# Stacked score operands of a cross-attention kernel: placed by DMA instead of by permutation matmuls

### What does this kernel compute?

```python
q = (x @ wq + bq).reshape(B, Sq, H, D).transpose(0, 2, 1, 3)
k = (y @ wk + bk).reshape(B, -1, H, D).transpose(0, 2, 1, 3)
scores = jnp.einsum('bhqd,bhkd->bhqk', q, k) / jnp.sqrt(D)   # D = 8, H = 16
attn = jax.nn.softmax(scores, axis=-1)
...
x = x + attention(layernorm(x), ctx)
x = x + moe_ffn(layernorm(x))
```

### Which lines change?

The placement matrices and the step "place_q" go. q_hi and q_lo get two buffers, by batch parity. SyncE now walks through `ORDER`: at step "q" it waits for q_hi, issues eight transfers of 32 rows of 512 floats inside SBUF (two quads for each group), waits for q_lo and issues four. From batch 2 on, four transfers of zeros first clear the quad of the row maxima, after the exponentials of the batch two before. GpSimd clears all of q_st at the start. Each group's score matmuls wait for all of that group's transfers. Stores of the output keep their place in the order, on the same queue.

```diff
 ORDER:
-            norm0 ctx_rep0 k0 k1 k2 moments1 k_bd0 xt0 k3 q0 place_q0 norm1 place_q0 k_bd1
-            place_q0*2 sq0 ctx_rep1 sq0*2 ctx_rep2 sq0*3 xt1 sq0*2 v0 q1 sq0 k_bd2 sq0*2 place_q1
-            sq0*2 place_q1 sq0*3 place_max0 place_q1 v1 sq1 ctx_rep3 place_q1 sq1*2 x_bo0 max0 v2 v3
+            norm0 ctx_rep0 k0 k1 k2 moments1 k_bd0 xt0 k3 q0  norm1  k_bd1
+             sq0 ctx_rep1 sq0*2 ctx_rep2 sq0*3 xt1 sq0*2 v0 q1 sq0 k_bd2 sq0*2 
+            sq0*2  sq0*3 place_max0  v1 sq1 ctx_rep3  sq1*2 x_bo0 max0 v2 v3
...
-            comb1 st2 place_q3*4 sq3 weigh2 unit1 sq3*3 den_copy2 sq3 down1 unit1 sq3*3 den2 down1
+            comb1 st2  sq3 weigh2 unit1 sq3*3 den_copy2 sq3 down1 unit1 sq3*3 den2 down1
 sync:
+            for kind, b, g in PLAN:
+                if kind == "q":
+                    if b == 0:
+                        sp.wait_ge(q_st_zeroed, 1)
+                    if b == 2:
+                        sp.wait_ge(zeros_ready, 1)
+                    if b >= 2:
+                        sp.wait_ge(exp_done, (b - 1) * NJ * G)
+                        for gr in range(G):
+                            sp.dma_start(q_st[QUAD * gr:QUAD * (gr + 1), b % 2, gr].bitcast(F32), zeros[:])                                .then_inc(q_st_ready[b % 2][gr], 16)
+                    for ready, src, parts in ((q_hi_ready, q_hi, (0, 2)), (q_lo_ready, q_lo, (1,))):
+                        sp.wait_ge(ready, b + 1)
+                        for gr in range(G):
+                            rows = slice(QUAD * gr, QUAD * (gr + 1))
+                            for part in parts:
+                                a = quads(gr)[part]
+                                sp.dma_start(q_st[QUAD * a:QUAD * (a + 1), b % 2, gr].bitcast(F32),
+                                             src[rows, b % 2].bitcast(F32)).then_inc(q_st_ready[b % 2][gr], 16)
+                elif kind == "store":
 ...
 gpsimd:
-            nc.gpsimd.memset(place[:].bitcast(F32), 0.0).then_inc(zeroed, 1)
+            nc.gpsimd.memset(zeros[:], 0.0).then_inc(zeros_ready, 1)
+            nc.gpsimd.memset(q_st[:].bitcast(F32), 0.0).then_inc(q_st_zeroed, 1)
 scalar:
+                    if b >= 2:
+                        act.wait_ge(*filled_by("sq", b - 2, T * G - 1))
-                elif kind == "place_q":
-                    copy_bank(q_st[:, b % 2, g], "place_q", b, g, done=q_st_ready)
 tensor:
-                elif kind == "place_q":
-                    ps, ready = take("place_q", b, g)
 ...
-                    nc.tensor.matmul(ps[:, 0:S], place[:, 0, g], q_hi[:], start=True, stop=False)
 ...
-                    nc.tensor.matmul(ps[:, 0:S], place[:, 1, g], q_lo[:], start=False, stop=True).then_inc(ready, 1)
 step "sq":
-                        pe.wait_ge(q_st_ready, b * G + gr + 1)
+                        pe.wait_ge(q_st_ready[b % 2][gr], 48 if b < 2 else 112)
```

More of the change, by code:

```diff
@@ L62, in build @@
         bq_sb = sb("bq_sb", [P, 1])
-        place = sb("place", [P, 2, G, P], F32R)
-        q_hi = sb("q_hi", [P, S], F32R)
-        q_lo = sb("q_lo", [P, S], F32R)
+        zeros = sb("zeros", [QUAD, S])
+        q_hi = sb("q_hi", [P, 2, S], F32R)
+        q_lo = sb("q_lo", [P, 2, S], F32R)
         wk_sb = sb("wk_sb", [C1, G, P])
@@ L147, in build @@
         q_lo_ready = sem("q_lo_ready")
-        place_ready = sem("place_ready")
-        q_st_ready = sem("q_st_ready")
+        zeros_ready = sem("zeros_ready")
+        q_st_zeroed = sem("q_st_zeroed")
+        q_st_ready = [[sem(f"q_st_{i}_{g}_ready") for g in range(G)] for i in range(2)]
         max_done = sem("max_done")
@@ L197, in build @@
         ORDER = """
-            norm0 ctx_rep0 k0 k1 k2 moments1 k_bd0 xt0 k3 q0 place_q0 norm1 place_q0 k_bd1
-            place_q0*2 sq0 ctx_rep1 sq0*2 ctx_rep2 sq0*3 xt1 sq0*2 v0 q1 sq0 k_bd2 sq0*2 place_q1
-            sq0*2 place_q1 sq0*3 place_max0 place_q1 v1 sq1 ctx_rep3 place_q1 sq1*2 x_bo0 max0 v2 v3
+            norm0 ctx_rep0 k0 k1 k2 moments1 k_bd0 xt0 k3 q0  norm1  k_bd1
+             sq0 ctx_rep1 sq0*2 ctx_rep2 sq0*3 xt1 sq0*2 v0 q1 sq0 k_bd2 sq0*2
+            sq0*2  sq0*3 place_max0  v1 sq1 ctx_rep3  sq1*2 x_bo0 max0 v2 v3
             st0 sq1*2 st0 sq1 st0 sq1*2 st0*2 split_gate0 st0 moments2 st0 sq1 sel0 weigh0 st0 sq1*2
             st0*2 sq1 weigh0 sq1 split_router0 sq1 x_bo1 st0 sq1 st0 sq1 place_max1 weigh0 split_up0
-            den_copy0 max1 norm2 den0 xt2 st1 inv0 st1 q2 st1*3 wo0 st1 place_q2*2 midnorm0 place_q2
-            st1 weigh1 st1 place_q2 st1 sq2 st1 x2t0 weigh1 st1 sq2 route0 combine0 router0 st1
+            den_copy0 max1 norm2 den0 xt2 st1 inv0 st1 q2 st1*3 wo0 st1  midnorm0
+            st1 weigh1 st1  st1 sq2 st1 x2t0 weigh1 st1 sq2 route0 combine0 router0 st1
             gap_exp0 unit0 sq2*3 den_copy1 weigh1 comb0 unit0 down0 sq2 den1 sq2 unit0 inv1 unit0
@@ L222, in build @@
                 PLAN.append((kind, b, sum(1 for s in PLAN if s[:2] == (kind, b))))
-        SINGLE = ("k", "v", "xt", "q", "place_q", "max", "den", "inv", "wo", "x2t", "router", "comb", "sq", "st")
+        SINGLE = ("k", "v", "xt", "q", "max", "den", "inv", "wo", "x2t", "router", "comb", "sq", "st")
         uses, bank_of, count_of, before = [], {}, {}, {}
@@ L252, in released @@
                     "den": (den_inv_ready, b + 1), "xt": (xt_lo_ready, b + 1),
-                    "q": (q_lo_ready, b + 1), "place_q": (q_st_ready, b * G + g + 1),
-                    "inv": (inv_t_ready, b + 1), "wo": (x2_ready, b + 1), "x2t": (x2t_lo_ready, b + 1),
+                    "q": (q_lo_ready, b + 1), "inv": (inv_t_ready, b + 1), "wo": (x2_ready, b + 1), "x2t": (x2t_lo_ready, b + 1),
                     "max": (q_max_ready, (b + 1) * G), "router": (router_read, b + 1),
@@ L300, in _ @@
             sp.dma_start(wd_sb[:, 0, :], sh_down_t).then_inc(ld["wd"], 16)
[L301 to L306, removed]
+            for kind, b, g in PLAN:
[17 more added lines that the diff above has]
+                elif kind == "store":
+                    for k, tok in enumerate(shares((b + 1) * NU - 1)):
+                        sp.wait_ge(y_ready, b + 1 + k)
+                        tiles = slice(tok.start // P, tok.stop // P)
+                        sp.dma_start(out[b].rearrange("(t p) d -> p t d", p=P)[:, tiles], y_sb[:, b % 2, tiles])\
+                            .then_inc(out_done[b % 2], 16)
             sp.wait_ge(out_done[0], 16 * (B // 2))
@@ L340, in _ @@
             nc.gpsimd.memset(comb_st[:].bitcast(F32), 0.0).then_inc(zeroed, 1)
-            nc.gpsimd.memset(place[:].bitcast(F32), 0.0).then_inc(zeroed, 1)
-            pool.wait_ge(zeroed, 4)
+            nc.gpsimd.memset(zeros[:], 0.0).then_inc(zeros_ready, 1)
+            nc.gpsimd.memset(q_st[:].bitcast(F32), 0.0).then_inc(q_st_zeroed, 1)
+            pool.wait_ge(zeroed, 3)
             inverse_root(0, 0)
[L344 to L350, removed]
             for kind, b, g in PLAN:
@@ L391, in _ @@
                     act.wait_ge(*filled_by("q", b, g))
+                    if b >= 2:
+                        act.wait_ge(*filled_by("sq", b - 2, T * G - 1))
                     if b == 0:
                         act.wait_ge(ld["bq"], 16)
-                    nc.scalar.activation(q_hi[:], bank("q", b, g)[:, 0:S], ACT.Identity,
+                    nc.scalar.activation(q_hi[:, b % 2], bank("q", b, g)[:, 0:S], ACT.Identity,
                                          bias=bq_sb[:]).then_inc(q_hi_ready, 1)
-                elif kind == "place_q":
-                    copy_bank(q_st[:, b % 2, g], "place_q", b, g, done=q_st_ready)
                 elif kind == "ctx_rep":
@@ L600, in _ @@
                     nc.vector.scalar_tensor_tensor(
-                        out=q_lo[:], in0=bank("q", b, g)[:, 0:S], scalar=bq_sb[:], in1=q_hi[:].bitcast(F32),
+                        out=q_lo[:, b % 2], in0=bank("q", b, g)[:, 0:S], scalar=bq_sb[:],
+                        in1=q_hi[:, b % 2].bitcast(F32),
                         op0=ALU.add, op1=ALU.subtract).then_inc(q_lo_ready, 1)
@@ L729, in _ @@
                     nc.tensor.matmul(ps[:, 0:S], wq_hi[:], xt_lo[:], start=False, stop=True).then_inc(ready, 1)
-                elif kind == "place_q":
-                    ps, ready = take("place_q", b, g)
[L733 to L736, removed]
-                    nc.tensor.matmul(ps[:, 0:S], place[:, 0, g], q_hi[:], start=True, stop=False)
-                    if g == 0:
-                        pe.wait_ge(q_lo_ready, b + 1)
-                    nc.tensor.matmul(ps[:, 0:S], place[:, 1, g], q_lo[:], start=False, stop=True).then_inc(ready, 1)
                 elif kind == "sq":
```

### What did one profiled run look like?

The page is one execution under the profiler, slowest core; times in us unless marked ns, Lnnn a source line. Parts: engine busy times, 40 slices in busy tenths (PEclk is TensorE's granted clock), DMA queues, the critical chain, the costliest instruction groups (busy, mean ns, idle before and its releaser), DMA issues.

```text
span 204.0 us, 3090 instructions
## 1 busy us (share of the span) xinstructions
PE 176.1 (86%) x1076; PEld 133.3 (65%) x1076; DVE 136.3 (67%) x387; ACT 94.2 (46%) x162; POOL 36.1 (18%) x59
## 2 busy tenths in 40 slices
PE   0007698899589999999999999999999999999991
PEld 0005376744264668988955688998548888989881
DVE  0401789976956589999763399988208888753751
ACT  2002364895497473123987723169364224532220
POOL 4203594039404000160200000040000200000000
PEclk9999979999999999999999999999999999999998
DMA  2107960000000000000010000000100000010002
GB/s 73 41 26 211 216 156 2 0 3 0 2 2 3 0 0 3 0 2 0 3 51 0 0 3 0 0 2 3 53 0 3 0 0 0 3 53 0 0 0 55
DMA packets 11302, 4.94 MB, mean 24 GB/s; under 512 B 4851, under 2 KB 11189, under 8 KB 11286
## 3 DMA queue, kind: packets, MB, share of 16 engines
q1 hardware_dynamic: 10614, 4.41, 8.5%
q10 hardware_dynamic: 672, 0.33, 0.6%
HBM read 3.69 MB, written 1.05 MB: 23 GB/s over the span
## 4 chain that ended last, share of the span: by engine, by line
PE 76%; DVE 8%; DMA 8%; ACT 3%; issue 2%; POOL 1%; SPq 0%; DVEq 0%
PE bank L694 16%; PE bank L777 9%; PE bank L670 8%; PE bank L672 8%; PE bank L671 8%; DMA wk_sb<-in_wk 8%; PE bank L760 5%; PE bank L659 4%; PE bank L678 4%; PE bank L748 4%; DVE neg_max L544 2%; ACT q_st L409 2%; PE bank L740 2%; PE bank L792 2%; PE bank L704 2%
## 5 line engine op out<-in xcount | busy, mean ns | idle before, releaser
L445 ACT ACTIVATE silu<-bank 128x512 f32<-128x512 f32 x36 | 21.5, 598 | 50.0 <-PE bank L672 49.2
L694 PEld LDWEIGHTS bank<-wd_sb,hid 128*128 128x128 f32 x288 | 35.8, 191 | 1.7 <-issue 0.2
L694 PE MATMUL bank<-wd_sb,hid 128*128 128x128 f32 x288 | 36.5, 275 | 0.0
L544 DVE TENSOR_REDUCE neg_max<-bank 128x4 f32<-128x308 f32 x64 | 26.8, 469 | 8.0 <-PE bank L748 8.0
L493 DVE TENSOR_TENSOR hid_u<-bank,silu 128x512 f32<-128x512 f32 (+1 forms) x33 | 22.1, 670 | 13.8 <-PE bank L672 12.6
L418 ACT ACTIVATE probs<-bank 102x512 f32<-102x512 f32 (+1 forms) x48 | 25.6, 611 | 9.2 <-PE bank L760 5.9
L498 DVE TENSOR_TENSOR hid<-bank,hid_u 128x512 f32<-128x512 f32 (+1 forms) x33 | 22.3, 675 | 1.1
L315 POOL TENSOR_SCALAR var_eps<-mean_var 128x4 f32<-128x4 f32 x8 | 1.9, 243 | 106.5 <-DVE mean_var L463 106.5
L704 PE MATMUL bank<-ctx_sb,wk_sb 97*128 97x308 f32 x8 | 4.5, 721 | 16.6 <-DMA wk_sb<-in_wk 16.6
L760 PE MATMUL bank<-q_st,k_bd 128*102 128x512 f32 (+1 forms) x48 | 16.9, 424 | 0.5 <-ACT q_st L409 0.5
L670 PE MATMUL bank<-x2t_hi,wg_hi 128*128 128x512 f32 x36 | 16.4, 456 | 0.0
(11 more groups left out here) (107 smaller groups left out, 300.7 us busy)
## 6 DMA issues: line engine op xcount, KB each, us to landing
x_sb<-in_x SPq DMA_DIRECT2D x3, 256.0 KB, 5.0
out_y<-y_sb SPq DMA_DIRECT2D x3, 256.0 KB, 2.3
wg_sb<-in_gate SPq DMA_DIRECT2D x1, 512.0 KB, 4.4
wu_sb<-in_up SPq DMA_DIRECT2D x1, 512.0 KB, 4.6
wd_sb<-in_down SPq DMA_DIRECT2D x1, 512.0 KB, 4.1
x_sb<-in_x ACTq DMA_DIRECT2D x1, 256.0 KB, 5.7
out_y<-y_sb SPq DMA_DIRECT2D x2, 128.0 KB, 2.7
wk_sb<-in_wk SPq DMA_DIRECT2D x1, 194.0 KB
```

What stands on the lines that cost most here:

```text
L445: nc.scalar.activation(silu[:, u % 2], bank("gate", b, g)[:], ACT.Silu).then_inc(silu_done, 1)
L544: nc.vector.tensor_reduce(neg_max[:, t, g * HG:(g + 1) * HG], bank("sq", b, m)[:, 0:GK].rearrange("p (h k) -> p h k", h=HG), AX.X, ALU.max ...
L694: ins = nc.tensor.matmul(acc_of(n, t)[:, t * D:(t + 1) * D], hid[:, u % 3, t * P:(t + 1) * P], wd_sb[:, p], start=(p == 0 and first), stop ...
```

### What were the times without the change?

| what | before |
|---|---|
| time, median of 3 runs | 206.07 us (204.39 to 206.44) |
| span of the profiled execution | 204.0 us |
| PE busy | 176.1 us (86%) |
| DVE busy | 136.3 us (67%) |
| ACT busy | 94.2 us (46%) |
| POOL busy | 36.1 us (18%) |
| chain that ended last, PE's share | 76% |
| chain, line 740 (second placement matmul) | 2% |
| PE line 737, 16 matmuls 128x512 | 7.3 us |
| PE line 740, 16 matmuls 128x512 | 7.5 us |

### Did it help?

New time over old: 1.109, so slower.

| | before | changed |
|---|---|---|
| time, median | 205.8 us | 227.9 us (227.2 to 229.2) |
| ratio | | 1.109 (1.104 to 1.115) |
| span of the profiled execution | 204.0 us | 227.1 us |
| chain that ended last, share of SyncE's queue (SPq) | 0% | 14% |
| mean granted clock of TensorE | 0.988 | 0.91 |

The account below looks back on a forecast made before the run. The prediction took TensorE, 86% busy with an in-order queue, to bound the kernel. It summed 206 + 4.2 (batch 0) + 3 (batch 1) + 3 (batch 3) - 1 (batch 2) - 1 (elsewhere) = 214 us, range 209 to 219.

Parts of the forecast that it names:

- The main cause: Each batch's first score matmul waits for SyncE's serially issued transfers, 7 us after the start of q_hi.
- the spacing of issues: On SyncE's queue, issues stand about 0.47 us apart, eight of them ahead of the ninth, which completes the first group.
- The landing: A 64 KB placement transfer was estimated to take 2 us to land.
- 4.2: Batch 0: ninth issue ends near 30.3, lands near 32.5, where the first score matmul started at 28.35: +4.2 us.
- batch 2: About ten microseconds from q_hi to first score matmul hide the transfers; removed matmuls give back about 1 us.
- what the removal gives back: Removed matmuls give back about 1 us in batch 2; waiting elsewhere absorbs about 1 more as ACT loses copies.
- its rival: Issues short, transfers land like copies; chain loses only placement pieces, about 4 us: 202 us; faster by over 1%: 0.07.
- 4.2 + 3 - 1 + 3 - 1: Batch 0 +4.2 us, batch 1 +3, batch 2 -1, batch 3 +3, waiting absorbed elsewhere in the order -1.

### Why was the prediction right in direction and wrong in size?

**The main cause, forecast and shown.** Score matmuls wait for transfers that one queue issues one after the other, and TensorE's in-order queue stands still for it. With no transfers and no wait for them the kernel takes 206.3 us, with them 227.9: 21.6 us. With four of each batch's twelve transfers issued by ACT beside SyncE's eight, same number and bytes, it took 218.7 us, so 9.2 us of the 21.6 come off by moving a third of the issues. With one score matmul of batch 3 moved behind other work, so that TensorE waited 0.77 us for it instead of 5.43, it took 224.5. The first score matmul of a batch was forecast 7 us after the start of q_hi (the high part of q, from which the transfers start); it came 7.8 us after it in batches 1, 2 and 3 (41.70 to 49.51, 74.07 to 81.92, 126.01 to 133.79).

**Mis-sized: the spacing of issues.** The forecast took 0.47 us, the distance of two load issues, though the next load took 0.76 us to issue; a transfer inside SBUF took 0.63 us (eight in 5.03 us). Eight of these are 1.3 us more; as the forecast also counted 0.5 us of issue ahead of the landing, which is measured from the start of the issue, 0.8 us is left. The landing was sized right: 2.0 us estimated, 2.0 the median measured; the Trainium skill, "DMA: Bandwidth & Descriptors", section "Anatomy of one DMA — SWDGE (gpsimd) path", gives a fixed cost of about 2.0 us, for transfers issued from GpSimd, and these of SyncE show the same. In batch 0 the loads ahead on the queue were done at 27.6 us instead of the 26.1 of the trace before, and with eight slower issues ahead of the one that counts the first score matmul was 6.55 us late (34.90 against 28.35), not 4.2. With the weight loads put behind the twelve transfers it started at 32.30, and the kernel took 226.1 us.

**Missed: what follows a wait.** The forecast ended each batch's loss with its first score matmul. But TensorE came out of the waits at the lower level of its clock: its mean granted clock fell from 0.988 to 0.91, and as the lower level is 0.5, that is by estimate (1 - 0.91) x 2 x 227 = 41 us at it, part of them idle. In batch 3 the first score matmul came at 133.79 instead of 112.28; less the 17.8 us of distance so far the wait cost 3.7 us, and the stretch behind it another 3.1. With the waits filled by matmuls whose result is overwritten, 2.6 us of this came back, with the wait unchanged. In batches 0 and 1 the groups also land 0.63 us apart, so the score matmuls, the row maxima and the next q behind them are spread out: 9.4 us behind at q_hi of batch 1 where 6.6 was the distance at the first score matmul. In the profiled execution with filled waits nothing came back in batches 0 and 1, as the clock then fell behind the spaced score matmuls. But another execution of that kernel had the clock at 1.00 throughout and took 222.7 us. So about 5 us of the 22 are the clock, and about 17 are the waits and what the spacing of the groups adds. That fits the profiled execution of the changed kernel: of its 24.3 us of distance, 15.4 arise up to the first score matmuls and 8.9 behind them. How much spacing alone costs was not measured.

**Missed: batch 2.** The forecast took about ten microseconds from q_hi of batch 2 to its first score matmul and let the transfers hide there. In these rows of the kernel before it is 6.3 us; ten is the distance to the second score matmul:

```profile
58.87 0.71 ACT L394 ACTIVATE q_hi<-bank,bq_sb 128x512 fp32r<-128x512 f32 x1
...
65.17 0.30 PE L748 MATMUL bank<-k_bd,q_st 128*128 128x308 f32 x1
...
68.94 0.30 PE L748 MATMUL bank<-k_bd,q_st 128*128 128x308 f32 x1
```

The chain of 7.8 us didn't fit into 6.3, and the batch cost 2.6 us (15.2 to 17.8 behind) instead of giving 1 back.

**Wrong: what the removal gives back.** The forecast took 2 us off in all for the removed matmuls and copies, and its rival, by which the change would be a gain, 4 us, from the 2% of the chain that the second placement matmul had. With the placement simply left out the kernel took 206.3 us, no less than before (205.5 beside it). In batch 0 the first score matmuls started 2.3 us earlier, but DVE began their row maxima at 28.57 instead of 28.71, since its normalisation of the next batch stood ahead. And ahead of batch 0's transposes for its expert layer the placement matmuls of batch 2 had filled a wait: without them TensorE stood idle for 2.3 us instead of 0.5, its clock fell to a mean of 0.86 in 60 to 72 us, and 1.6 us were lost; eight filler matmuls, whose result is overwritten, kept the clock at 1.0 there, and the kernel took 204.7 us.

**The sum.** Forecast were 4.2 + 3 - 1 + 3 - 1 = 8 us. The profiled executions have 9.4 up to q_hi of batch 1, 5.7 up to the first transposed score matmul, 2.6 in batch 2, 6.9 in batch 3 and -0.3 behind it, 24.3 us, of which the span keeps 23.1 as the last output transfer ended sooner behind its data (3.3 us instead of 4.5). So about half of what the forecast lacked lies in batches 0 and 1 (15.1 us against 7.2), and a quarter each in batch 2 (2.6 against -1) and batch 3 (6.9 against 3). The profiled execution was the longest of four; between the medians the loss is 22.1 us.

### What carries over to other kernels?

Cost a placement by DMA as a chain: producer, then the number of issues on one queue up to the last one that the first consumer needs, then the landing; here 0.7 + 8 x 0.63 + 2.0 = 7.7 us (7.8 measured) for 64 KB pieces, where the kernel with matmul and copy had 4.0 to 4.2 us in batches 1 and 3, with other work of TensorE in between. Look at what else the DMA engines move at that time: beside the weight loads the same transfers took up to 5.6 us to land. Find in the trace the distance from the producer to the very first consumer, and put that much other work of the in-order engine in between, or split the issues over queues. Before counting a removed matmul as a gain, look at what its engine would do instead: if it would wait, the matmul was free, and may have kept the clock up, as the eight filler matmuls did.

### What did the runs show that was not expected?

- Issues of 64 KB transfers inside SBUF took 0.63 us each on SyncE's queue and 0.62 to 0.68 on ACT's (four in 2.49 and 2.71 us), where the shortest issues of plain loads stood 0.47 apart (the longest took 2.9 us). ACT did no other work while it issued.
- TensorE's clock fell behind a wait of 2.3 us: with the placement left out, the matmul behind that wait started at 67.19 and those behind it ran at the lower level; with the wait cut to 0.5 us by filler matmuls it stayed at the upper one, the granted clock of 60 to 72 us being 0.86 and 1.00.
- 34 filler matmuls ahead of the first score matmul of batch 0 held the clock at 1.00 in 24 to 36 us, but behind them, with a wait of 1.0 us and score matmuls 0.6 us apart, it fell: 0.86 in 36 to 48 us. That was the execution of 226.1 us; another of the same kernel kept 1.00 throughout and took 222.7.
- Transfers of 64 KB inside SBUF landed in 2.0 us, but in 2.5 to 5.6 us where they ran beside the loads of the expert weights.
- The kernel with nothing in place of the placement was no faster than the one with 32 matmuls of 512 columns and sixteen ACT copies more: 206.3 against 205.5 us.
